# The idle products are taken out, and their PSUM bank takes the second half of the local scores

### Which function is being tuned?

```python
# _L0_attn_ref, 16 heads of 8, windows of 32
sc = jnp.einsum('bhnid,bhnjd->bhnij', Qb, Kw) / np.sqrt(D)
sc = jnp.where(mask[None, None], sc, -jnp.inf)
p = jax.nn.softmax(sc, axis=-1)
...
# _L1_attn_ref
def step(state, t):
    inp_t, gate_t, u_t = t
    s = jnp.tanh(state @ A.T + u_t)
    s = gate_t * s + (1.0 - gate_t) * inp_t
    return (s, s)
```

### What does the change do?

The function that issues the idle product is gone, and so is its call in every step below 860. The second half of the local scores is written to b7 in place of b5 and issued in step 6 of the tile, right behind the first half's products and the latent query projection, in place of step 8. Its wait is for the masking of the previous tile's second half. The latent scores in step 10 wait for the first masking of their tile in place of the second. VectorE reads the second half from b7.

```diff
--- before.py
+++ after.py
@@ -358,7 +358,6 @@
 G0 = F0 - 16
 TS0 = 868
 TILES = NJ * NT
-BUSY = 860
 GE = TS0 + STRIDE * TILES + 60
 FFN_LINKS = 9
 SPLITS = 3 * E
@@ -555,10 +554,6 @@
     with nc.Block() as block:
         @block.tensor
         def _(e):
-            def keep_busy():
-
-                e.matmul(b7, m.identh[:, :], m.bst[:, 0, :], start=True, stop=True)
-
             def first_norm(j, k):
                 if k in (-13, -11):
                     h = 0 if k == -13 else 1
@@ -604,12 +599,11 @@
                     e.wait_ge(s_kt, u + 1)
                     scores(u, 0)
                     e.matmul(b3[:, 0:P], m.wgq[:, :], xnT(u)[:, WIN:XW], start=True, stop=True).then_inc(s_gq, 1)
-                elif k == 8:
                     scores(u, 1)
                 elif k == 10:
                     e.wait_ge(s_ql, u + 1)
                     e.wait_ge(s_spread, 4 * j + 3)
-                    e.wait_ge(s_sm, 2 * u + 2)
+                    e.wait_ge(s_sm, 2 * u + 1)
                     e.matmul(b5[:, 0:wide(u)], gq, gkh[:, u % B, 0:wide(u)], start=True, stop=False)
                     e.matmul(b5[:, 0:wide(u)], gq, gkl[:, u % B, 0:wide(u)], start=False, stop=True).then_inc(s_ls, 1)
                 elif k in (13, 15):
@@ -662,13 +656,13 @@
 
             def scores(u, n):
                 if n:
-                    e.wait_ge(s_sm, 2 * u + 1)
+                    wait(e, s_sm, 2 * u)
                 else:
                     e.wait_ge(s_qx, u + 1)
                     wait(e, s_lsub, u)
                 for i in range(2):
                     b = 2 * n + i
-                    last = e.matmul(b5[:, HG * KW * i:HG * KW * (i + 1)], qx[:, b, :, :].rearrange("p h q -> p (h q)"),
+                    last = e.matmul((b5, b7)[n][:, HG * KW * i:HG * KW * (i + 1)], qx[:, b, :, :].rearrange("p h q -> p (h q)"),
                                     kx[:, :, WIN * b:WIN * b + KW], start=True, stop=True)
                 last.then_inc(s_sc, 1)
 
@@ -842,8 +836,6 @@
                 r, s = divmod(G, P)
                 if 0 <= r < NJ:
                     step(G)
-                if G < BUSY:
-                    keep_busy()
                 if 0 <= r - 1 < NJ:
                     ending(r - 1, s)
                 for j, h, n in drives_at(G):
@@ -1247,7 +1239,7 @@
                     e.wait_ge(s_sc, 2 * u + n + 1)
                     wait(e, s_exp, 2 * u - 1 + n)
                     e.tensor_tensor(Sc[:, n, :, :].rearrange("p (b g) k -> p b g k", b=2),
-                                    b5.rearrange("p (b g k) -> p b g k", b=2, g=HG),
+                                    (b5, b7)[n].rearrange("p (b g k) -> p b g k", b=2, g=HG),
                                     m.cmask[:, 1 if j == 0 else 0, 2 * n:2 * n + 2, :].rearrange("p b (o k) -> p b o k", o=1).broadcast_to([P, 2, HG, KW]),
                                     ALU.add).then_inc(s_sm, 1)
                 elif k in (8, 10):
```

### What did one profiled run look like?

The page is one execution under the profiler, slowest core; times in us unless marked ns, Lnnn a source line. Parts: engine busy times, 40 slices in busy tenths (PEclk is TensorE's granted clock), DMA queues, the critical chain, the costliest instruction groups (busy, mean ns, idle before and its releaser), DMA issues.

```text
span 2383.2 us, 54459 instructions
## 1 busy us (share of the span) xinstructions
PE 1951.0 (82%) x20736; PEld 1565.5 (66%) x20736; DVE 1206.8 (51%) x4054; ACT 948.6 (40%) x3130; POOL 896.7 (38%) x1033
## 2 busy tenths in 40 slices
PE   1888889888888988888898898998876877876864
PEld 0555666666766766666676676677776876766863
DVE  5466555554566465575555446445453444433433
ACT  0444443333434434434433343434443533533532
POOL 3444322252252243334235134325445344244243
PEclk9998997988989969989987797879998988988987
DMA  4211600000000000000000000044657877877863
GB/s 105 72 63 58 208 2 1 2 19 2 1 19 1 2 14 6 1 7 14 1 2 19 2 1 13 11 161 151 211 188 253 282 246 237 282 238 232 282 227 111
DMA packets 145587, 223.17 MB, mean 94 GB/s; under 512 B 16961, under 2 KB 115601, under 8 KB 145329
## 3 DMA queue, kind: packets, MB, share of 16 engines
q0 software_dynamic: 34688, 161.51, 19.8%
q1 hardware_dynamic: 106752, 57.18, 8.4%
q10 hardware_dynamic: 3888, 1.00, 0.2%
HBM read 176.64 MB, written 42.99 MB: 92 GB/s over the span
## 4 chain that ended last, share of the span: by engine, by line
PE 49%; DVE 15%; POOL 13%; issue 10%; ACT 6%; DMA 5%; POOLq 0%; DVEq 0%; SPq 0%; ACTq 0%
PE psum L746 8%; POOL work L1144 5%; PE psum L560 5%; PE psum L671 4%; PE psum L679 4%; POOL xs L1134 3%; DMA work<-xs 3%; PE psum L600 3%; PE psum L623 3%; DVE work L1487 3%; ACT work L1014 2%; ACT psum L985 2%; DVE work L1364 2%; PE psum L809 1%; PE psum L806 1%
## 5 line engine op out<-in xcount | busy, mean ns | idle before, releaser
L746 PEld LDWEIGHTS psum<-work,w5T 128*128 128x128 f32 x2048 | 357.6, 214 | 249.4 <-DVE work L1364 232.1
L1364 DVE TENSOR_TENSOR work<-psum,work 128x8 f32<-128x8 f32 x1024 | 174.6, 170 | 652.5 <-ACT psum L985 644.8
L985 ACT ACTIVATE psum<-psum 128x8 f32<-128x8 f32 x1024 | 165.9, 162 | 848.8 <-PE psum L746 843.7
L746 PE MATMUL psum<-work,w5T 128*128 128x8 f32 x2048 | 395.9, 266 | 102.3 <-DVE work L1364 96.7
L560 PE MATMUL psum<-bst,identh 128*128 128x512 f16 x1064 | 426.0, 414 | 0.8 <-PEq L184 0.8
L806 PE MATMUL psum<-work,bst 128*128 128x128 f16 x1472 | 335.7, 228 | 9.3 <-DMA work<-wd,work 9.3
L809 PE MATMUL psum<-work 128*128 128x128 f16 x1472 | 336.1, 228 | 0.0
L807 PE MATMUL psum<-work 128*128 128x128 f16 x1472 | 336.0, 228 | 0.0
L808 PE MATMUL psum<-work 128*128 128x128 f16 x1472 | 336.0, 228 | 0.0
L1157 POOL DMA_INDIRECT work<-wd,work x184 | 174.2, 947 | 334.4 <-PE psum L838 307.0
L1082 POOL TENSOR_TENSOR work<-work 128x512 f32<-128x512 f32 x128 | 136.4, 1066 | 426.6 <-DVE work L1256 426.4
(11 more groups left out here) (283 smaller groups left out, 4343.4 us busy)
## 6 DMA issues: line engine op xcount, KB each, us to landing
xs<-work SPq DMA_DIRECT2D x8, 1472.0 KB, 13.4
work<-xs SPq DMA_DIRECT2D x184, 64.0 KB
ys<-work SPq DMA_DIRECT2D x184, 64.0 KB
work<-in_W SPq DMA_DIRECT2D x24, 256.0 KB, 2.8
wd<-work SPq DMA_DIRECT2D x48, 128.0 KB, 1.8
X<-in_x SPq DMA_DIRECT2D x8, 512.0 KB, 8.9
out<-X SPq DMA_DIRECT2D x8, 512.0 KB, 5.7
work<-wd,work POOLq DMA_INDIRECT x184, 5.9
```

The lines of the kernel that those rows point to most:

```text
L746: e.matmul(U[:, B * s:B * s + B], AT, R[:, :, past:past + 1].rearrange("p b o -> p (b o)"), start=False, stop=True, skip_group_check=True) ...
L985: e.activation(u, u, ACT.Tanh).then_inc(s_th, 1)
L1364: e.tensor_tensor(R[:, :, s:s + 1].rearrange("p b o -> p (b o)"), U[:, B * s:B * s + B], g[:, :, s:s + 1].rearrange("p b o -> p (b o)"), A ...
```

### What were the times without the change?

| | |
|---|---|
| median of 3 runs | 2380.13 us (2365.18 to 2380.41) |
| profiled execution: own time, span | 2384.95 us, 2383.2 us |
| TensorE busy (matmuls), mean granted clock | 1951.0 us (82%), 0.888 |
| VectorE, ScalarE, GpSimd busy | 1206.8, 948.6, 896.7 us |
| idle product L560 | x1064, median 376 ns, first at 40.8 us, last at 1552.3 us |
| recurrence product L746 | x2048 (two passes a step), mean 266 ns |

### What was expected?

TensorE's instruction stream was taken to bound the sweep, which runs until the last idle product at 1552 us. The terms summed as 2380 - 80 - 25 + 140 = 2415 us, with a range of 2290 to 2530 us.

### Did it help?

The kernel now needs 9.0% more time.

The changed kernel takes 2590.82 us (4 runs, 2587.11 to 2594.55) against 2380.27 us before (median of 4 runs): 210 us slower. The ratio, from the means, is 1.0897, 95% interval 1.0846 to 1.0948.

What follows compares the result with a forecast made beforehand.

Steps and rivals of the forecast that it cites:

- 80 us for the idle product: In the sweep, removing the idle product frees two thirds of its 119 us of the chain: 80 us gained.
- 25 us for the scores' freer waits: Latent scores no longer wait for the second masking: 0.4 us in each of 64 tiles, 25 us gained.
- 140 us for a lower clock: In the sweep, mean clock falling from 0.86 to 0.70 without idle products stretches other TensorE work: 140 us lost.
- The direction, slower: Whole kernel: slower than before, 2415 against 2380 us; chance of slower by over 1% 0.48.
- the other TensorE work on the path at full clock: TensorE's chain time in the sweep besides the idle product: 617 us, or 530 us of full-clock work at 0.86.
- issuing both halves in one go only moves work: Both halves' local scores issued together in the tile: claimed only to move work, with no time counted.
- the 2540 us that I counted for a mean clock of 0.60: Low-clock case for the sweep: a mean clock of 0.60 gives about 2540 us.
- The strongest way to the other side: Clock falls only where TensorE waits on VectorE, stays 0.86: about 2240 us; chance of faster by over 1% 0.38.

### Why was the prediction wrong?

The main cause of the 210 us is TensorE's granted clock. With the idle products alone taken out the kernel took 2567.62 us beside 2387.74 us, ratio 1.0755, and the clock between 300 and 1500 us fell from 0.87 to 0.64. With idle products of zeros put back into the changed kernel it took 2435.50 us at 0.84, where the changed kernel took 2590.82 us at 0.65. Between, idle products of 256 columns in place of 512 gave 0.73 and 2484.44 us.

The Trainium skill, in its page "TensorE: Matmul & The Clock Gate", section "What's actually happening", says that "the default state is throttled, and activity releases the throttle". The runs agree: clocks of 0.64, 0.73, 0.87 and 0.97 with 0, 256, 512 and 1024 idle columns a step.

Point by point. The forecast was 2380 us before, less 80 us for the idle product, less 25 us for the scores' freer waits, plus 140 us for a lower clock: 2415 us, with a range up to 2530 us. The time was 2591 us.

- The direction, slower, and its mechanism, a clock that falls without the idle products, were right.
- The gain of 80 us from the product's own time was two thirds, by judgement, of its 119 us of the chain. The kernel with two products a step, which took 2393.49 us at 0.97, and the one with none, beside the kernel before, give about 81 us. That rests on the assumption that a second product costs what the first does, and the rounding of the clocks leaves 67 to 97 us; so this term is borne out, but that it is met so closely is luck.
- The price of the clock, forecast at 140 us, is the step that failed most. I took the other TensorE work on the path at full clock for 530 us and the clock for 0.70. The runs that keep the scores' old order give about 630 us and 0.64: 630 x (1/0.64 - 1/0.87) = 260 us. Of the 120 us that were missing, 72 come from the clock, since 530 x (1/0.64 - 1/0.86) would be 212 us, and 48 from the work. The work was sized by TensorE's average share of the chain over the whole span, 49%, spread evenly; the stretch where the change acts has more of it.
- The scores' new arrangement, forecast as a gain of 25 us, is a loss, and this sign is the second step that failed: the changed kernel's ratio is 1.0897, that of the kernel with the idle products alone out 1.0755, about 34 us. The wait that it removes, for the second masking, was on the chain, but the masking itself stayed there, since VectorE must do it before a later gate product. In return the block of all four score products stands ahead of the next recurrence product, 2.15 us in the changed kernel, and the two steps behind it have less for TensorE to do while the recurrence makes its round. With idle products in place and the second half's products put back two steps later, the kernel took 2401.96 us, against 2435.50 us with the early issue, and TensorE waited 378.7 us before the recurrence's product, against 427.6 us.
- That issuing both halves in one go only moves work was the thought that missed this: here, in an in-order stream beside a recurrence, work moved from one step into a fuller one cost 1.3%.
- The range ended at 2530 us, just under the 2540 us that I counted for a mean clock of 0.60. The clock stayed at 0.65 and the time still went past it: a clock of 0.64 alone would have made 2487 us, and the under-sized work and the sign of the scores' term, neither of which I had varied, did the rest.

Over 400 to 1300 us of the kernel before the chain reads, in shares of that stretch:

```profile
by line: PE psum L746 11.2%; issue 9.7%; PE psum L560 7.1%; PE psum L671 6.7%; POOL xs L1134 5.5%; PE psum L679 5.1%; PE psum L600 4.2%; PE psum L623 3.3%; ACT psum L985 3.0%; DVE work L1364 2.7%; PE psum L634 2.3%; PE psum L725 1.7%; DVE w
```

The recurrence's product (L746), the scores (L671), the weighted sums (L679) and the values' product (L600) take 27% of this stretch, where they take 19% of the whole span.

With the terms as estimated the sum is 2380 - 81 + 260 + 34 = 2593 us. It tests nothing, as the terms were worked out from these same kernels.

The strongest way to the other side that I named was that the clock falls only where TensorE waits anyway. The mean clocks refute it, and so do single falls: at 936 us the changed kernel falls to 0.50 after 4 us with 3.54 us of recorded TensorE work. The trace of the kernel before could have told: it falls at 854 us after 4 us in which the records have TensorE busy without a break.

What stays open: with the late issue, but the second bank and the changed waits, the kernel is 0.70% (0.42 to 0.98%) slower than before, and TensorE's waits are longer by some 60 us than with the old bank and waits (378.7 us against 319.0 us before the recurrence's product). Its clock is 0.85 where the kernel before has 0.87, which by the estimate above, 630 x (1/0.85 - 1/0.87) = 17 us, could be the whole 0.7%. Whether the earlier latent scores or the bank brings this about was not isolated.

### What carries over to other kernels?

A product that nobody reads is to be judged by two prices, its time on the path and the clock that it holds: here one 512-column product a step cost about 81 us and saved about 260 us, both by estimate, and a second one cost as much as it saved. Before such a product is removed, run the kernel without it and with two of it. The two runs together give an estimate of both prices; one with a smaller product lies between the others and does not separate them. In a stream that a recurrence paces, do not assume that issuing other work as early as its data allow is free: here two steps later was faster. And size the work that a lower clock stretches in the stage where it acts.

### What did the hardware show that I had not expected?

The clock fell to the half level at 936 us of the changed kernel although the records had TensorE busy 1.54 and 2.00 of the two 2 us before it, and at 854 us of the kernel before after 2.00 and 2.00: the busy share of the profile alone does not tell whether the clock holds. The Trainium skill's page "TensorE: Matmul & The Clock Gate", section "HAM oscillation — how this bites in real kernels", describes a kernel whose TensorE waits for DMA in every tile and starts each one at the half clock. The falls told here differ from that: the one at 926 us came among waits on VectorE of 0.73 us at most, the one at 936 us after a single one of 0.46 us, and the one at 854 us after none in the 4 us before it.

Products whose moving operand is all zero held the clock as well as those with data (0.86 and 0.87); the kernel took 2379.68 us with them beside 2386.71 us, 0.3% less.
